# Local attention on one core: score banks by half of a head pair, norms of the queries in the exponential's scale, masks written by ACT

## The chip, the core and the metric

The kernel runs on one core of one Trainium2 chip. Its engines run side by side and are tied by semaphores alone: PE (matrix multiply, writes the PSUM banks), ACT, DVE and POOL (elementwise work), and SP, which issues DMAs. The metric is the device time of one execution in microseconds, the median of several runs.

## What is computed

A state space layer and a small network surround the part that matters here: two layers (DEPTH = 2) of local attention with a feed-forward block, over 4 x 1024 tokens of 128 numbers. Cut to the attention:

```python
q, k, v = split(shift_token(x) @ wqkv)          # 8 heads of 64
q = l2norm(q) * qs; k = l2norm(k) * ksc
q, k = rotary_xpos(q, k)                        # q * cos * scale + rotate_half(q) * sin * scale
# windows of 64 tokens; each sees its own window and the one before it
sim = einsum('bhwid,bhwjd->bhwij', q * 8.0, k_of_two_windows)
sim = where((i < j) | (i > j + 64) | (j == -1), -max, sim)
o = softmax(sim) @ v_of_two_windows
x = x + o @ wo
```

## The kernel before

**Tiles and steps.** A layer has 32 tiles of 128 tokens (two windows each). Every engine runs `pipeline` (L623): step n calls the engine's functions in a fixed order, each with its own lag, so that a function with lag 2 works on tile n - 2. Steps -1 to 4 are unrolled, steps 5 to 28 are a hardware loop of two steps a turn, the rest are unrolled. An engine executes strictly in this order, so a function that waits holds all behind it. Per step:

- PE (L708): `qk` (n), `turn_o` (n-3), `turn_qk` (n-1), `project` (n-3), `v` (n-1), `turn_p` (n-2), `scores` (n-1), `pv` (n-2).
- ACT (L756): `squares` (n), `turned_q` and `turned_k` (n-1), `rnorm` (n), `values` (n-1), `turned_p` (n-2), `exponentials` (n-1).
- DVE (L821): `outputs` (n-3), `rotated` (n-1), `turned_o` (n-3), `norms` (n), `residual` (n-3), `normed` (n), `cosines` (n), `maxima` (n-1).
- POOL (L840): `shifted` (n+1) copies the tokens of the next tile, `sines` (n).
- SP: two DMAs a tile carry the values into the order that even heads' windows need.

**The way of one tile.** PE makes queries and keys (L643, L644) in PSUM banks 0 and 1. ACT squares them (L732), DVE sums the squares per head (L777) and clamps the sum (L780), ACT takes the logarithm and the exponential of -1/2 of it (L737, L740), which is 1/norm. DVE refines this by one Newton step (L785, L787, L789) and multiplies all 1024 columns by it (L793, `normed`). DVE multiplies by the cosines (L800), POOL by the sines (L838), DVE adds the two (L807, `rotated`). PE transposes the result (L656) and ACT copies it out: queries at L715, keys at L719 and, once more, the half that the next tile needs too, at L720.

**Scores.** Two banks (4 and 5), one for each way w in which a window pairs with its neighbour. PE first writes the mask into each bank, as a matmul of the identity with the mask in bf16 (L664), and adds 32 small products of queries and keys (L672). DVE takes the negated maximum over each row of 128 (L819), and ACT applies exp(x + bias) to each of the eight blocks of 128 columns, the bias being that maximum (L751). Probabilities are transposed by PE (L680), copied by ACT (L745), multiplied with the values (L691), divided by their sum on DVE (L763, L766), transposed again (L699), copied (L772) and projected (L705).

L813 is the residual. Lines of other stages that are named below: L1157 and L1181 are ACT instructions of the last stage of the kernel.

Of the kernel before, what the change touches and what calls it, by code (L numbers as in the profile page):

```python
# [48 lines left out]
def shape_constants():  # L49
# [22 lines left out]
    first = np.concatenate([own, np.full((P, WIN), -1e38)], 1)  # L72
    even = np.concatenate([own, before], 1)
    odd = np.concatenate([before, own], 1)
    masks = np.stack([first] + [even] * (TPB - 1) + [odd], 1)
# [32 lines left out]
held qk_nw  # L108
# [4 lines left out]
def build(nc, a, out):  # L113
    with ExitStack() as ctx:
# [19 lines left out]
        maskb = sb("maskb", TPB + 1, P, dt=BF16)  # L134
# [45 lines left out]
        maskf = area(at + 3 * G * P, TPB + 1, P)  # L180
# [397 lines left out]
        KT = cut(2, PAIRS, 3, WIN)  # L578
# [9 lines left out]
        nrm = sb("nrm", 4, 2 * HEADS)  # L588
        mxs, rin = sb("mxs", 2 * PAIRS), sb("rin", HEADS)
# [49 lines left out]
        def pe_attention(pe, L):  # L639
            def qk(t, par):  # L640
                within(pe, s.hc, L, t + 1)
                within(pe, s.qk_n, L, t)
                pe.matmul(PS[:, 0, :], HC[:, par, :], wqkv[:, 0:INNER], start=True, stop=True)  # L643
                pe.matmul(PS[:, 1, :], HC[:, par, :], wqkv[:, INNER:2 * INNER], start=True, stop=True).then_inc(s.qk, 1)  # L644
# [14 lines left out]
            def scores(t, par):  # L659
                within(pe, s.qkT, L, t + 1)  # L660
                within(pe, s.ex, L, t)
                for w in range(2):
                    m = maskb[:, cols(t & 7, 1), :] if w == 0 else maskb[:, TPB:TPB + 1, :]
                    pe.matmul(PS[:, 4 + w, :], identb[:, :], m.to_broadcast([P, PAIRS, P]), start=True, stop=False, skip_group_check=True)  # L664


                for hp in range(PAIRS):
                    for w in range(2):
                        for e in range(2):
                            rows, o = slice(DH * e, DH * e + DH), WIN * (e ^ w)  # L670
                            k = KT[rows, par, hp, 0:2, :] if w == 0 else KT[rows, par, hp, 0:3:2, :]
                            x = pe.matmul(PS[o:o + WIN, 4 + w, hp * P:(hp + 1) * P], QH[rows, par, hp, w * WIN:w * WIN + WIN], k,  # L672
                                          start=False, stop=(hp == PAIRS - 1), skip_group_check=True)
                x.then_inc(s.sim, 1)
# [8 lines left out]
            def pv(t, par):  # L683
# [5 lines left out]
                for h in range(HEADS):  # L689
                    for w in range(2):  # L690
                        x = pe.matmul(PS[WIN * w:WIN * w + WIN, 6 + h // 4, (h % 4) * (DH + 1):(h % 4 + 1) * (DH + 1)],  # L691
                                      PTs[:, w * PAIRS + h // 2, (h % 2 ^ w) * WIN:(h % 2 ^ w) * WIN + WIN],
# [14 lines left out]

            pipeline(pe, TILES, TILES + 3, ((0, qk), (3, turn_o), (1, turn_qk), (3, project), (1, v), (2, turn_p), (1, scores), (2, pv)), 5, 12)  # L708


        def act_attention(act, L):
# [5 lines left out]
            def turned_k(t, par):  # L717
                kt = PS[:, 3, :].rearrange("p (h w q) -> p h w q", h=PAIRS, w=2)
                act.activation(KT[:, par, :, 0:3:2, :], kt, ACT.Copy)  # L719
                act.activation(KT[:, 1 - par, :, 1, :], kt[:, :, 1, :], ACT.Copy).then_inc(s.qkT, 1)  # L720

# [7 lines left out]
            def squares(t, par):  # L729
                within(act, s.qk, L, t + 1)  # L730
                within(act, s.qk_ssq, L, t)
                act.activation(SQ, PS[:, 0:2, :].rearrange("p j (h d) -> p j h d", h=HEADS), ACT.Square).then_inc(s.qk_sq, 1)  # L732

# [13 lines left out]
            def exponentials(t, par):  # L747
                within(act, s.mx, L, t + 1)
                within(act, s.pt, L, t - 1)
                for k in range(2 * PAIRS):  # L750
                    x = act.activation(EX[:, par, k, :], PS[:, 4 + k // PAIRS, (k % PAIRS) * P:(k % PAIRS + 1) * P], ACT.Exp, bias=mxs[:, k:k + 1])  # L751
                x.then_inc(s.ex, 1)

            hold(act, s.held)
            act.preload_act_table_set("natural_log_exp_and_others")
            pipeline(act, TILES, TILES + 3, ((0, squares), (1, turned_q), (1, turned_k), (0, rnorm), (1, values), (2, turned_p), (1, exponentials)), 5, 12)  # L756


        def dve_attention(dve, L):
# [22 lines left out]
            def normed(t, par):  # L782

                within(dve, s.qk_rn, L, t + 1)
                dve.tensor_tensor(nrm[:, 3, :], nrm[:, 2, :], nrm[:, 2, :], ALU.mult).then_inc(s.qk_nw, 1)  # L785
                within(dve, s.qk_nw, 3 * L, 3 * t + 1)
                dve.scalar_tensor_tensor(nrm[:, 3, :], nrm[:, 3, :], -0.5 * SS_SCALE, nrm[:, 0, :], ALU.mult, ALU.mult).then_inc(s.qk_nw, 1)  # L787
                within(dve, s.qk_nw, 3 * L, 3 * t + 2)
                dve.scalar_tensor_tensor(nrm[:, 3, :], nrm[:, 3, :], 1.5, nrm[:, 2, :], ALU.add, ALU.mult).then_inc(s.qk_nw, 1)  # L789
# [3 lines left out]
                dve.tensor_tensor(QN.rearrange("p j h d -> p (j h) d"), PS[:, 0:2, :].rearrange("p j (h d) -> p (j h) d", h=HEADS),  # L793
                                  nrm[:, 3, :].unsqueeze(2).to_broadcast([P, 2 * HEADS, DH]), ALU.mult).then_inc(s.qk_n, 1)

            def cosines(t, par):
                within(dve, s.qk_n, L, t + 1)
                within(dve, s.qk_rot, L, t)
# [16 lines left out]
            def maxima(t, par):  # L815
# [3 lines left out]
                dve.tensor_reduce(mxs[:, :], sc, AX_X, ALU.max, negate=True).then_inc(s.mx, 1)  # L819

# [3 lines left out]
        def pool_attention(pool, L):  # L824
# [9 lines left out]
            def sines(t, par):  # L834
                within(pool, s.qk_n, L, t + 1)
                within(pool, s.qk_rot, L, t)
# [7 lines left out]
        def sp_attention(sp, L):  # L844
            def even_values(t, par):
# [4 lines left out]
                for rows, of in ((slice(0, 64), par), (slice(64, 128), 1 - par)):  # L850
                    sp.dma_start(VE[rows, par, :, :], VO[rows, of, :, :]).then_inc(ve[par], 16)
# [607 lines left out]
```

## Time and profile before

| | |
|---|---|
| median of 3 runs | 1186.91 us (1185.19 to 1189.93) |
| profiled execution, its own time | 1192.93 us |
| its span, first to last instruction | 1191.1 us |
| busy over the span | PE 946.2, DVE 883.4, ACT 599.3, POOL 514.0 us |
| mean granted TensorE clock | 0.931 of full speed |
| attention, first layer | about 142 to 488 us, the feed-forward block after it to 572 us |

How to read it: a row of the timeline gives start and duration in us, engine, line, operation, output and input, how many instructions are merged, and in brackets how long the engine idled before it and what ended that. A row of the grouped view gives count, busy us in total, mean ns of one, and the idle time before the group. A row of the waits gives who waited for whom: us in total, times, the longest. A row of the windows view gives the stretch and its length, then the busy us of PE, PE's weight loads, DVE, ACT and POOL (instructions in brackets), the granted clock of PE, the DMA share and GB/s. Busy time is no limit by itself: what ends each wait decides.

### The profile page before, as it was taken

To read this page: it belongs to the slowest core of one execution; us is meant where nothing else is said; L and a number is where in the kernel's file an instruction comes from. 1 tells how busy PE (TensorE), PEld (TensorE's weight loads), DVE (VectorE), ACT (ScalarE), POOL (GpSimd) and SP (SyncE) were. 2 spreads that over 40 slices of the span, in tenths; PEclk is the share of its full clock that TensorE was granted. 3 is DMA by queue.
4 is the path that set the end of the run, shared out by engine and by line. 5 is a ranking of instruction groups with operands and counts; after the bars stand their busy time and mean duration, and the time that the engine had idled before them with its cause. 6 is when DMAs were issued, how large, how long until landed. Compare 5 with 4: busy or idle time off the path is not lost.

```text
span 1191.1 us, 23507 instructions
## 1 busy us (share of the span) xinstructions
PE 946.2 (79%) x7845; PEld 616.6 (52%) x7845; DVE 883.4 (74%) x1713; ACT 599.3 (50%) x1364; POOL 514.0 (43%) x455
## 2 busy tenths in 40 slices
PE   3357369988989888699589989898985996488886
PEld 2346236666666665444156666666664443465553
DVE  3976868888888886365478888888883663989970
ACT  4022636666666666122266666666663332256653
POOL 0999634333333332121133333333341210787870
PEclk9868779999999999599799999999998998699999
DMA  7222201111111111100011111111110000000000
GB/s 222 86 73 91 88 19 28 28 27 27 27 27 27 27 27 28 38 0 1 20 28 28 29 27 28 27 29 27 29 30 9 1 1 0 1 10 13 15 18 18
DMA packets 29075, 38.10 MB, mean 32 GB/s; under 512 B 10003, under 2 KB 17118, under 8 KB 28638
## 3 DMA queue, kind: packets, MB, share of 16 engines
q1 hardware_dynamic: 29022, 37.42, 11.7%
q8 instruction: 30, 0.49, 0.2%
q14 instruction: 23, 0.19, 0.1%
HBM read 18.27 MB, written 2.10 MB: 17 GB/s over the span
## 4 chain that ended last, share of the span: by engine, by line
DVE 31%; PE 23%; POOL 22%; ACT 12%; issue 10%; POOLq 1%; DMA 0%; DVEq 0%; ACTq 0%
POOL arena L838 18%; DVE arena L807 7%; DVE arena L793 7%; PE PS L656 6%; ACT arena L715 3%; ACT arena L719 2%; PE PS L1128 2%; PE PS L908 2%; PE PS L909 2%; PE PS L1087 1%; POOL arena L1334 1%; ACT nrm L740 1%; DVE nrm L789 1%; ACT arena L720 1%; ACT arena L335 1%
## 5 line engine op out<-in xcount | busy, mean ns | idle before, releaser
L838 POOL TENSOR_TENSOR arena<-arena,ropes 128x1024 f32<-128x1024 f32 x64 | 213.0, 3328 | 103.6 <-DVE arena L793 103.6
L751 ACT ACTIVATE arena<-PS,mxs 128x128 f32<-128x128 f32 x512 | 139.3, 383 | 166.9 <-DVE mxs L819 166.9
L828 POOL COPY arena<-XA 64x128 f32 (+1 forms) x64 | 18.3, 285 | 300.4 <-PE PS L649 275.8
L656 PE MATMUL PS<-ident,arena 128*128 128x128 f32 x512 | 72.5, 286 | 57.4 <-DVE arena L807 57.4
L656 PEld LDWEIGHTS PS<-ident,arena 128*128 128x128 f32 x512 | 56.9, 144 | 76.5 <-DVE arena L807 76.5
L807 DVE TENSOR_TENSOR arena<-arena 128x1024 f32<-128x1024 f32 x64 | 78.4, 1225 | 22.8 <-POOL arena L838 22.8
L643 PE MATMUL PS<-wqkv,arena 128*128 128x512 f32 x128 | 75.7, 674 | 19.6 <-DVE arena L793 12.7
L777 DVE TENSOR_REDUCE nrm<-arena 128x16 f32<-128x1024 f32 x64 | 78.1, 1220 | 15.5 <-ACT arena L732 12.9
L800 DVE TENSOR_TENSOR arena<-arena,ropes 128x1024 f32<-128x1024 f32 x64 | 78.4, 1226 | 11.7 <-DVE arena L793 11.2
L819 DVE TENSOR_REDUCE mxs<-PS 128x8 f32<-128x1024 f32 x64 | 77.9, 1217 | 6.7 <-PE PS L672 6.7
L732 ACT ACTIVATE arena<-PS 128x1024 f32<-128x1024 f32 x64 | 68.6, 1073 | 24.6 <-PE PS L644 24.6
L928 ACT ACTIVATE arena<-PS,b1c 128x512 f32<-128x512 f32 (+1 forms) x48 | 32.9, 686 | 94.7 <-PE PS L909 94.7
L793 DVE TENSOR_TENSOR arena<-PS,nrm 128x1024 f32<-128x1024 f32 x64 | 78.4, 1224 | 2.5
L1334 POOL TENSOR_TENSOR arena<-arena 128x1024 f32<-128x1024 f32 x32 | 68.5, 2165 | 23.4 <-issue 20.7
L680 PEld LDWEIGHTS PS<-ident,arena 128*128 128x128 f32 x512 | 56.6, 142 | 41.4 <-issue 41.4
L691 PE MATMUL PS<-arena 128*64 128x65 f32 x2048 | 74.6, 225 | 2.2 <-ACT arena L745 2.2
L691 PEld LDWEIGHTS PS<-arena 128*64 128x64 f32 x2048 | 65.8, 138 | 13.5 <-issue 10.7
L745 ACT ACTIVATE arena<-PS 128x1024 f32<-128x1024 f32 x64 | 65.5, 1024 | 13.9 <-PE PS L680 8.9
L705 PE MATMUL PS<-arena,wo 128*128 128x128 f32 x512 | 70.0, 281 | 3.1 <-DVE arena L772 3.1
L672 PE MATMUL PS<-arena 64*64 64x128 f32 x2048 | 70.7, 275 | 0.0
L672 PEld LDWEIGHTS PS<-arena 64*64 64x64 f32 x2048 | 55.2, 132 | 27.1 <-issue 27.1
L644 PE MATMUL PS<-wqkv,arena 128*128 128x512 f32 x128 | 68.9, 621 | 0.0
(226 smaller groups left out, 2091.2 us busy)
## 6 DMA issues: line engine op xcount, KB each, us to landing
arena<-arena SPq DMA_DIRECT2D x128, 130.0 KB, 2.3
XB<-in_L_ffn_up_weights SPq DMA_DIRECT2D x9, 512.0 KB, 3.7
XB<-in_L_ffn_down_weights SPq DMA_DIRECT2D x9, 512.0 KB, 3.6
arena<-in_L_attn_x SPq DMA_DIRECT2D x2, 1024.0 KB, 6.0
out_x<-arena SPq DMA_DIRECT2D x8, 256.0 KB, 2.3
wqkv<-in_L_ffn_wqkv SPq DMA_DIRECT2D x2, 768.0 KB, 5.1
ropec<-in_rope SPq DMA_DIRECT2D x1, 1024.0 KB, 6.7
wmod<-in_L_wmod SPq DMA_DIRECT2D x2, 384.0 KB
```

The lines of the kernel that those rows point to most:

```text
L643: pe.matmul(PS[:, 0, :], HC[:, par, :], wqkv[:, 0:INNER], start=True, stop=True)
L656: x = pe.transpose(PS[:, 2 + j, hp * P:(hp + 1) * P], QR[:, j, 2 * hp:2 * hp + 2, :], ident[:, :])
L672: x = pe.matmul(PS[o:o + WIN, 4 + w, hp * P:(hp + 1) * P], QH[rows, par, hp, w * WIN:w * WIN + WIN], k, start=False, stop=(hp == PAIRS - 1 ...
L691: x = pe.matmul(PS[WIN * w:WIN * w + WIN, 6 + h // 4, (h % 4) * (DH + 1):(h % 4 + 1) * (DH + 1)], PTs[:, w * PAIRS + h // 2, (h % 2 ^ w) * ...
L751: x = act.activation(EX[:, par, k, :], PS[:, 4 + k // PAIRS, (k % PAIRS) * P:(k % PAIRS + 1) * P], ACT.Exp, bias=mxs[:, k:k + 1])
L777: dve.tensor_reduce(nrm[:, 0, :], SQ.rearrange("p j h d -> p (j h) d"), AX_X, ALU.add).then_inc(s.qk_ss, 1)
L793: dve.tensor_tensor(QN.rearrange("p j h d -> p (j h) d"), PS[:, 0:2, :].rearrange("p j (h d) -> p (j h) d", h=HEADS), nrm[:, 3, :].unsquee ...
L800: dve.tensor_tensor(QC, QN, tab, ALU.mult).then_inc(s.qk_c, 1)
L807: dve.tensor_tensor(QR.rearrange(halves, x=2), QC.rearrange(halves, x=2), QS.rearrange(halves, x=2)[:, :, ::-1, :], ALU.add).then_inc(s.qk ...
L819: dve.tensor_reduce(mxs[:, :], sc, AX_X, ALU.max, negate=True).then_inc(s.mx, 1)
L838: pool.tensor_tensor(QS, QN, tab, ALU.mult).then_inc(s.qk_s, 1)
L1334: pool.tensor_tensor(QT[:, i, :, :].rearrange("p d (h e) -> p d h e", e=HD1), QKE[:, m % 2, i, 0:D].rearrange("p (h d) -> p d h", d=HD1).u ...
```

## The change

The masks are no longer put into the score banks by PE. ACT copies them there (`masked`, 1024 columns, both banks), as the last function of its step, for the tile whose scores come in the next step; PE's products then add to what is there. So that PE adds rather than overwrites, two matmuls per layer write both banks once at the layer's start. The banks now divide the scores by the half e of a head pair (even and odd heads), not by w. The masks become a table of eight instead of nine, whose rows differ between the two windows of a tile.

The queries are no longer multiplied by 1/norm. ACT copies them as they are (`queries`, 512 columns), `normed` on DVE handles the keys alone (512 columns), and 1/norm of the queries enters as the exponential's scale, a pointer operand for each head. The maxima are multiplied by it in a new small DVE instruction (8 columns) before they serve as bias, and 1/norm is kept for two tiles (`rqk`). The exponentials wait for that product (`mx_s`).

The transposed keys lie in a ring of four windows for each head pair, so that the second copy of `turned_k` goes. The value DMAs take other halves of the partitions, same sizes and number. `cosines` and `sines` wait for `qk_q` too, `qk` waits for `qk_q` of the tile before.

```diff
--- before.py
+++ after.py
...
@@ -575,7 +576,8 @@
         SQ, QN, QC, QS = (cut(2, HEADS, DH) for _ in range(4))
         assert cut.at >= TOK
         QH = cut(2, PAIRS, P)
-        KT = cut(2, PAIRS, 3, WIN)
+        KT = cut(PAIRS, 4, WIN)
+        cut(PAIRS * 2 * WIN)
         assert cut.at <= 2 * TOK
         QR = cut(2, HEADS, DH)
         cut(PAIRS * 2 * P)
@@ -585,8 +587,9 @@
         assert cut.at >= 3 * TOK
         VO = cut(2, HEADS, DH + 1)
         ON, OT = cut(HEADS, DH), cut(2, PAIRS, P)
-        nrm = sb("nrm", 4, 2 * HEADS)
-        mxs, rin = sb("mxs", 2 * PAIRS), sb("rin", HEADS)
+        nrm = sb("nrm", 3, 2 * HEADS)
+        mxs, mxr, rin = sb("mxs", 2 * PAIRS), sb("mxr", 2 * PAIRS), sb("rin", HEADS)
+        rqk = sb("rqk", 2, 2 * HEADS)
 
         HSG_AT = cut.at
         HSG, HNG, HFG = cut(2, BANK), cut(4, P), cut(2, BANK)
@@ -640,6 +643,7 @@
             def qk(t, par):
                 within(pe, s.hc, L, t + 1)
                 within(pe, s.qk_n, L, t)
+                within(pe, s.qk_q, L, t)
                 pe.matmul(PS[:, 0, :], HC[:, par, :], wqkv[:, 0:INNER], start=True, stop=True)
                 pe.matmul(PS[:, 1, :], HC[:, par, :], wqkv[:, INNER:2 * INNER], start=True, stop=True).then_inc(s.qk, 1)
 
@@ -658,18 +662,14 @@
 
             def scores(t, par):
                 within(pe, s.qkT, L, t + 1)
-                within(pe, s.ex, L, t)
-                for w in range(2):
-                    m = maskb[:, cols(t & 7, 1), :] if w == 0 else maskb[:, TPB:TPB + 1, :]
-                    pe.matmul(PS[:, 4 + w, :], identb[:, :], m.to_broadcast([P, PAIRS, P]), start=True, stop=False, skip_group_check=True)
-
-
+                within(pe, s.masked, L, t + 1)
+                hold(pe, s.held)
                 for hp in range(PAIRS):
                     for w in range(2):
+                        keys = slice(2 * par, 2 * par + 2) if w else (slice(0, 4, 3), slice(1, 3))[par]
                         for e in range(2):
-                            rows, o = slice(DH * e, DH * e + DH), WIN * (e ^ w)
-                            k = KT[rows, par, hp, 0:2, :] if w == 0 else KT[rows, par, hp, 0:3:2, :]
-                            x = pe.matmul(PS[o:o + WIN, 4 + w, hp * P:(hp + 1) * P], QH[rows, par, hp, w * WIN:w * WIN + WIN], k,
+                            rows, o = slice(DH * e, DH * e + DH), WIN * w
+                            x = pe.matmul(PS[o:o + WIN, 4 + e, hp * P:(hp + 1) * P], QH[rows, par, hp, o:o + WIN], KT[rows, hp, keys, :],
                                           start=False, stop=(hp == PAIRS - 1), skip_group_check=True)
                 x.then_inc(s.sim, 1)
 
@@ -689,7 +689,7 @@
                 for h in range(HEADS):
                     for w in range(2):
                         x = pe.matmul(PS[WIN * w:WIN * w + WIN, 6 + h // 4, (h % 4) * (DH + 1):(h % 4 + 1) * (DH + 1)],
-                                      PTs[:, w * PAIRS + h // 2, (h % 2 ^ w) * WIN:(h % 2 ^ w) * WIN + WIN],
+                                      PTs[:, h % 2 * PAIRS + h // 2, w * WIN:w * WIN + WIN],
                                       (VE, VO)[w][:, par, h, :], start=True, stop=True)
                 x.then_inc(s.pv, 1)
 
@@ -705,6 +705,8 @@
                     x = pe.matmul(PS[:, 7, 0:P], wo[:, hp, :], OT[:, par, hp, :], start=(hp == 0), stop=(hp == PAIRS - 1))
                 x.then_inc(s.wo_ps, 1)
 
+            for e in range(2):
+                pe.matmul(PS[:, 4 + e, :], identb[:, :], maskb[:, 0:1, :].to_broadcast([P, PAIRS, P]), start=True, stop=True)
             pipeline(pe, TILES, TILES + 3, ((0, qk), (3, turn_o), (1, turn_qk), (3, project), (1, v), (2, turn_p), (1, scores), (2, pv)), 5, 12)
 
 
@@ -716,8 +718,7 @@
 
             def turned_k(t, par):
                 kt = PS[:, 3, :].rearrange("p (h w q) -> p h w q", h=PAIRS, w=2)
-                act.activation(KT[:, par, :, 0:3:2, :], kt, ACT.Copy)
-                act.activation(KT[:, 1 - par, :, 1, :], kt[:, :, 1, :], ACT.Copy).then_inc(s.qkT, 1)
+                act.activation(KT[:, :, 2 * par:2 * par + 2, :], kt, ACT.Copy).then_inc(s.qkT, 1)
 
             def values(t, par):
                 within(act, s.v, L, t + 1)
@@ -731,6 +732,11 @@
                 within(act, s.qk_ssq, L, t)
                 act.activation(SQ, PS[:, 0:2, :].rearrange("p j (h d) -> p j h d", h=HEADS), ACT.Square).then_inc(s.qk_sq, 1)
 
+            def queries(t, par):
+                within(act, s.qk_s, L, t)
+                within(act, s.qk_c, L, t)
+                act.activation(QN[:, 0, :, :], PS[:, 0, :].rearrange("p (h d) -> p h d", h=HEADS), ACT.Copy).then_inc(s.qk_q, 1)
+
             def rnorm(t, par):
 
                 within(act, s.qk_ssq, L, t + 1)
@@ -745,15 +751,24 @@
                 act.activation(PTs, PS[:, 2:4, :].rearrange("p w (h q) -> p (w h) q", h=PAIRS), ACT.Copy).then_inc(s.ptT, 1)
 
             def exponentials(t, par):
-                within(act, s.mx, L, t + 1)
+                within(act, s.mx_s, L, t + 1)
                 within(act, s.pt, L, t - 1)
                 for k in range(2 * PAIRS):
-                    x = act.activation(EX[:, par, k, :], PS[:, 4 + k // PAIRS, (k % PAIRS) * P:(k % PAIRS + 1) * P], ACT.Exp, bias=mxs[:, k:k + 1])
+                    h = 2 * (k % PAIRS) + k // PAIRS
+                    x = act.activation(EX[:, par, k, :], PS[:, 4 + k // PAIRS, (k % PAIRS) * P:(k % PAIRS + 1) * P], ACT.Exp, bias=mxr[:, k:k + 1],
+                                       scale=rqk[:, par, h:h + 1])
                 x.then_inc(s.ex, 1)
+
+            def masked(t, par):
+                within(act, s.qk, L, t + 1)
+                within(act, s.ex, L, t)
+                hold(act, s.held)
+                act.activation(PS[:, 4:6, :].rearrange("p e (h k) -> p (e h) k", h=PAIRS), maskb[:, cols(t & 7, 1), :].to_broadcast([P, 2 * PAIRS, P]),
+                               ACT.Copy).then_inc(s.masked, 1)
 
             hold(act, s.held)
             act.preload_act_table_set("natural_log_exp_and_others")
-            pipeline(act, TILES, TILES + 3, ((0, squares), (1, turned_q), (1, turned_k), (0, rnorm), (1, values), (2, turned_p), (1, exponentials)), 5, 12)
+            pipeline(act, TILES, TILES + 3, ((0, squares), (1, turned_q), (1, turned_k), (0, rnorm), (0, queries), (1, values), (2, turned_p), (1, exponentials), (0, masked)), 5, 12)
 
 
         def dve_attention(dve, L):
@@ -782,19 +797,22 @@
             def normed(t, par):
 
                 within(dve, s.qk_rn, L, t + 1)
-                dve.tensor_tensor(nrm[:, 3, :], nrm[:, 2, :], nrm[:, 2, :], ALU.mult).then_inc(s.qk_nw, 1)
+                within(dve, s.ex, L, t - 1)
+                r = rqk[:, par, :]
+                dve.tensor_tensor(r, nrm[:, 2, :], nrm[:, 2, :], ALU.mult).then_inc(s.qk_nw, 1)
                 within(dve, s.qk_nw, 3 * L, 3 * t + 1)
-                dve.scalar_tensor_tensor(nrm[:, 3, :], nrm[:, 3, :], -0.5 * SS_SCALE, nrm[:, 0, :], ALU.mult, ALU.mult).then_inc(s.qk_nw, 1)
+                dve.scalar_tensor_tensor(r, r, -0.5 * SS_SCALE, nrm[:, 0, :], ALU.mult, ALU.mult).then_inc(s.qk_nw, 1)
                 within(dve, s.qk_nw, 3 * L, 3 * t + 2)
-                dve.scalar_tensor_tensor(nrm[:, 3, :], nrm[:, 3, :], 1.5, nrm[:, 2, :], ALU.add, ALU.mult).then_inc(s.qk_nw, 1)
+                dve.scalar_tensor_tensor(r, r, 1.5, nrm[:, 2, :], ALU.add, ALU.mult).then_inc(s.qk_nw, 1)
                 within(dve, s.qk_nw, 3 * L, 3 * t + 3)
                 within(dve, s.qk_s, L, t)
                 within(dve, s.qk_c, L, t)
-                dve.tensor_tensor(QN.rearrange("p j h d -> p (j h) d"), PS[:, 0:2, :].rearrange("p j (h d) -> p (j h) d", h=HEADS),
-                                  nrm[:, 3, :].unsqueeze(2).to_broadcast([P, 2 * HEADS, DH]), ALU.mult).then_inc(s.qk_n, 1)
+                dve.tensor_tensor(QN[:, 1, :, :], PS[:, 1, :].rearrange("p (h d) -> p h d", h=HEADS),
+                                  rqk[:, par, HEADS:].unsqueeze(2).to_broadcast([P, HEADS, DH]), ALU.mult).then_inc(s.qk_n, 1)
 
             def cosines(t, par):
                 within(dve, s.qk_n, L, t + 1)
+                within(dve, s.qk_q, L, t + 1)
                 within(dve, s.qk_rot, L, t)
                 tab = ropes[:, cols(t & 7, 1), 0:2, :].rearrange("p t j d -> p (t j) d").unsqueeze(2).to_broadcast([P, 2, HEADS, DH])
                 dve.tensor_tensor(QC, QN, tab, ALU.mult).then_inc(s.qk_c, 1)
@@ -817,6 +835,9 @@
                 within(dve, s.ex, L, t)
                 sc = PS[:, 4:6, :].rearrange("p w (h k) -> p (w h) k", h=PAIRS)
                 dve.tensor_reduce(mxs[:, :], sc, AX_X, ALU.max, negate=True).then_inc(s.mx, 1)
+                within(dve, s.mx, L, t + 1)
+                dve.tensor_tensor(mxr[:, :].rearrange("p (e h) -> p e h", e=2), mxs[:, :].rearrange("p (e h) -> p e h", e=2),
+                                  rqk[:, par, 0:HEADS].rearrange("p (h e) -> p e h", e=2), ALU.mult).then_inc(s.mx_s, 1)
 
             pipeline(dve, TILES, TILES + 3, ((3, outputs), (1, rotated), (3, turned_o), (0, norms), (3, residual), (0, normed), (0, cosines), (1, maxima)), 5, 12)
 
@@ -833,6 +854,7 @@
 
             def sines(t, par):
                 within(pool, s.qk_n, L, t + 1)
+                within(pool, s.qk_q, L, t + 1)
                 within(pool, s.qk_rot, L, t)
                 tab = ropes[:, cols(t & 7, 1), 2:4, :].rearrange("p t j d -> p (t j) d").unsqueeze(2).to_broadcast([P, 2, HEADS, DH])
                 pool.tensor_tensor(QS, QN, tab, ALU.mult).then_inc(s.qk_s, 1)
@@ -847,8 +869,10 @@
                 hold(sp, s.held)
                 within(sp, s.pv, L, t - 1)
                 hold(sp, s.held)
-                for rows, of in ((slice(0, 64), par), (slice(64, 128), 1 - par)):
-                    sp.dma_start(VE[rows, par, :, :], VO[rows, of, :, :]).then_inc(ve[par], 16)
+                first, second = slice(0, WIN), slice(WIN, P)
+                own, before = (first, second) if par == 0 else (second, first)
+                sp.dma_start(VE[own, par, :, :], VO[first, par, :, :]).then_inc(ve[par], 16)
+                sp.dma_start(VE[before, par, :, :], VO[second, 1 - par, :, :]).then_inc(ve[par], 16)
             for t in range(2):
                 even_values(t, t)
             with sp.Fori(0, TILES // 2 - 1) as q:
```

## Rows read from the trace of the kernel before

**Rows 1.** Windows view, a stretch of the first layer's attention.
```profile
250.00:350.00 100.00, 90.02 (x1013) 61.40 (x1012) 85.64 (x132) 64.70 (x162) 39.05 (x30) 1.00 0.12 27
```

**Rows 2.** Waits between 250 and 450 us, 20 steps.
```profile
ACT arena L751 <- DVE mxs L819: 52.5, 20, 2.6
...
DVE arena L807 <- POOL arena L838: 5.4, 20, 0.3
...
DVE nrm L777 <- ACT arena L732: 2.5, 11, 0.2
```

**Rows 3.** Timeline of DVE, two steps.
```profile
255.92 1.22 DVE L819 TENSOR_REDUCE mxs<-PS 128x8 f32<-128x1024 f32 x1
...
265.92 1.22 DVE L819 TENSOR_REDUCE mxs<-PS 128x8 f32<-128x1024 f32 x1
...
270.30 1.22 DVE L777 TENSOR_REDUCE nrm<-arena 128x16 f32<-128x1024 f32 x1 [0.23 <-ACT arena L732]
271.55 0.17 DVE L780 TENSOR_SCALAR nrm<-nrm 128x16 f32<-128x16 f32 x1
...
272.39 0.17 DVE L785 TENSOR_TENSOR nrm<-nrm 128x16 f32<-128x16 f32 x1 [0.21 <-ACT nrm L740]
272.60 0.17 DVE L787 SCALAR_TENSOR_TENSOR nrm<-nrm 128x16 f32<-128x16 f32 x1
...
273.09 1.22 DVE L793 TENSOR_TENSOR arena<-PS,nrm 128x1024 f32<-128x1024 f32 x1
274.55 1.23 DVE L800 TENSOR_TENSOR arena<-arena,ropes 128x1024 f32<-128x1024 f32 x1 [0.23 <-DVE arena L793]
275.69 1.22 DVE L819 TENSOR_REDUCE mxs<-PS 128x8 f32<-128x1024 f32 x1
```

**Rows 4.** Timeline of ACT, the same step.
```profile
267.17 2.18 ACT L751 ACTIVATE arena<-PS,mxs 128x128 f32<-128x128 f32 x8 [2.63 <-DVE mxs L819]
269.19 1.08 ACT L732 ACTIVATE arena<-PS 128x1024 f32<-128x1024 f32 x1
270.65 0.60 ACT L715 ACTIVATE arena<-PS 128x512 f32<-128x512 f32 x1 [0.39 <-PE PS L656]
...
271.62 0.39 ACT L720 ACTIVATE arena<-PS 128x256 f32<-128x256 f32 x1
271.88 0.23 ACT L737 ACTIVATE nrm<-nrm 128x16 f32<-128x16 f32 x1
272.14 0.22 ACT L740 ACTIVATE nrm<-nrm 128x16 f32<-128x16 f32 x1
```

**Rows 5.** Instructions grouped by line and shape, whole span.
```profile
L751 ACT ACTIVATE arena<-PS,mxs 128x128 f32<-128x128 f32 x512 | 139.3, 383 | 166.9 <-DVE mxs L819 166.9
...
L745 ACT ACTIVATE arena<-PS 128x1024 f32<-128x1024 f32 x64 | 65.5, 1024 | 13.9 <-PE PS L680 8.9
...
L766 DVE TENSOR_TENSOR arena<-PS,rin 128x512 f32<-128x512 f32 x64 | 44.2, 691 | 5.7 <-DVE rin L763 4.1
...
L664 PE MATMUL PS<-maskb,identb 128*128 128x512 bf16 x80 | 27.7, 379 | 0.6 <-ACT arena L720 0.6
L1157 ACT ACTIVATE arena<-PS,arena 128x128 f32<-128x128 f32 x64 | 24.1, 457 | 32.3 <-POOL arena L1315 32.3
...
L1181 ACT ACTIVATE arena<-PS 128x128 f32<-128x128 f32 x8 | 2.3, 285 | 10.1 <-PE PS L1088 10.1
```

**Rows 6.** The page's DMA issues, the value DMAs of the attention.
```profile
arena<-arena SPq DMA_DIRECT2D x128, 130.0 KB, 2.3
```

**Rows 7.** Windows view, the first layer's fill and its drain.
```profile
162.00:172.00 10.00, 6.49 (x48) 3.23 (x47) 6.09 (x8) 5.25 (x15) 3.90 (x3) 0.84 0.12 27
...
465.00:475.00 10.00, 8.30 (x96) 6.18 (x94) 3.88 (x6) 4.63 (x12) 0.00 (x0) 0.83 0.13 28
```

**Rows 8.** Timeline of PE at the end of the first layer's attention.
```profile
457.63 1.06 PE L705 MATMUL PS<-arena,wo 128*128 128x128 f32 x8
...
467.13 1.87 PE L705 MATMUL PS<-arena,wo 128*128 128x128 f32 x8
```

More of the change, by code:

```diff
@@ L71, in shape_constants @@
     before = np.where(c >= i, 0.0, -1e38)
[L72 to L75, printed above, removed]
+    second = np.concatenate([before, own], 1)
+    late = p[:, None] >= WIN
+    first, even, odd = (np.where(late, second, np.concatenate(x, 1))
+                        for x in ((own, np.full((P, WIN), -1e38)), (own, before), (before, own)))
+    masks = np.stack([first, odd] + [even, odd] * (TPB // 2 - 1), 1)
     chan = p[:, None] // CH == np.arange(CG)[None, :]
@@ L107 @@
 bu_t bu_y bd_t bd_y bias_w bb_t bb_y bb_sel bb_ps wc_ps wc wd_ps wd bcol
-held qk_nw
+held qk_nw qk_q mx_s masked
 """.split()
@@ L133, in build @@
         ropec = sb("ropec", TPB, 4, DH)
-        maskb = sb("maskb", TPB + 1, P, dt=BF16)
+        maskb = sb("maskb", TPB, P, dt=BF16)
         chan, srow = sb("chan", CG), sb("srow", P)
@@ L179, in build @@
         bwr, cmp = area(0, 2, 4 * HIDDEN // 2, of=XB), area(2 * HIDDEN * 2, 2, HIDDEN, of=XB)
-        maskf = area(at + 3 * G * P, TPB + 1, P)
+        maskf = area(at + 3 * G * P, TPB, P)
         places, taken = [], 0
```

## Prediction

> **What bounds the kernel now.** I read, in this order, the windows view, the waits, the DVE and ACT timelines of one step, and the instructions grouped by shape. In a quiet stretch of the attention stage no engine is full: PE is busy 90 of 100 us, DVE 86, ACT 65, POOL 39, with PE's clock at 1.00, which is its 2.4 GHz level [rows 1]. So the stage is a ring of waits between engines, and the work is to find the ring. It turns once a step. DVE's maxima (L819) start at 255.92, 265.92 and 275.69 [rows 3], so a step takes (275.69 - 255.92)/2 = 9.885 us. There are 32 steps a layer and two layers.
>
> Two rings are nearly equally long. The POOL ring is: rotated keys and queries (L807) waits for POOL's sines (L838), which wait for `normed` (L793), which waits for ACT's `rnorm`, which stands behind `turned_q` and `turned_k` on ACT. Its mark is the wait of L807 on L838 in every step, 0.27 us each [rows 2]. The ACT ring is: maxima, eight exponentials, the squares of the next tile, `norms`, `rnorm`, `normed`, `cosines`, maxima. Its mark is that L777 waits for the squares of L732 in 11 of 20 steps, by at most 0.2 us [rows 2]. The reader should add up this second ring from the timelines [rows 3, 4], because nearly all that the change adds lies on it:
> maxima start to first exponential 1.25 (265.92 to 267.17); exponentials to squares 2.02 (to 269.19); squares to norms 1.11 (to 270.30); norms to its clamped sum 1.42 (to the end of L780, 271.72); to the logarithm 0.16 (271.88); to L785 0.51; to normed 0.70; to cosines 1.46; to the next maxima 1.14. The sum is 9.77, the length of this very step. In this step it has no slack; the steps between last 10.00 us (255.92 to 265.92 [rows 3]) and leave it 0.23.
>
> **The change part by part**, as what each part adds to that ring.
>
> *Two PE matmuls with the masks go* (L664, 0.38 us each [rows 5]): 0.59 us of PE. PE is in neither ring with its scores: the maxima start back to back with the cosines [rows 3], so they do not wait for the scores. This saves nothing.
>
> *`normed` on DVE halves*, 1024 to 512 columns. L766 is the same operation at that size, 0.69 against 1.23 us [rows 3, 5]: -0.54. The queries' half goes to ACT as a copy of 512 columns behind `rnorm`, about 0.6 us as L715 is [rows 4]. It starts no later than about 0.4 us after the second nrm activation starts and ends about 1 us after it; `normed` ends later than that (0.25 + 0.70 + 0.69 after it), so the copy is hidden. Its cover is those small DVE operations; were they gone it would cost up to 0.6. The additional wait on `qk_q` stands in front of the cosines and the sines. The cosines start 0.23 us after `normed` ends [rows 3] with two waits; a third I put at +0.07, between 0 and 0.15.
>
> *`turned_k` loses its second copy* (L720): the logarithm then no longer starts 0.16 us behind the clamped sum but right behind it, 0.04: -0.12 on the ACT ring. On the POOL ring it saves 0.26 (L720 to L737 [rows 4]).
>
> *A small DVE product comes between the maxima and the exponentials.* It depends on the maxima, and a dependent operation of that size costs from start to start 0.21 us (L785 to L787 [rows 3]). +0.21, bounds 0.17 and 0.4, if the wait is slow to issue. It also pushes the outputs on DVE by 0.2 us, which the wait of L807 on POOL absorbs.
>
> *Each exponential gets a second pointer operand, the scale.* The rows price it. At 128 columns out of PSUM, L1181 without a pointer takes 285 ns, L751 with one 383, L1157 with two 457 [rows 4, 5]. Eight of L751 last 2.18 us, so they start 0.257 us apart. L1157 runs in groups of four: 24.1 us over 16 groups is 1.506 us a group, so (1.506 - 0.457)/3 = 0.350 apart. The eight then last 7 x 0.350 + 0.457 = 2.91 us, +0.73. The lower bound is +0.5, the step from none to one pointer (0.257 less 0.285 - 0.09 of overlap, eight times), and the upper +0.9.
>
> *The masks become an ACT copy of 1024 columns into the score banks, queued between the exponentials and the next squares.* This is the largest term and the part on the wrong engine. The trace has no ACT instruction that writes PSUM. L745 copies 1024 columns in 1.02 us, L732 takes 1.07 [rows 4, 5]; the columns alone, from L745 less L715 (1.024 - 0.597 over 512), need 0.85. I take 1.02, overlapped by 0.09 with what follows: +0.93, bounds 0.77 and 1.0. The copy also waits until the last exponential has ended, where the squares now start 0.16 us before that (267.17 + 2.18 against 269.19 [rows 4]), and its wait then issues with a computed column, as the cosines do: 0.23 us. Together +0.39, bounds 0.2 and 0.5. Behind it in ACT's queue are the squares, then `turned_q`, `turned_k` and `rnorm`, and so DVE's norms, PE's scores and POOL's sines all wait for it. The Trainium skill (ScalarE: Activation LUTs, "Step-by-step: what each stage is for") says that PSUM is the lower-latency destination for this engine. No row here shows such a write. By it the copy would lie nearer to its lower bound, some 0.1 us a step or 6 us in all below my sum.
>
> *The rest*: the value DMAs keep number and size, and another partition order for them has no row that prices it; they land in 2.3 us [rows 6] and have most of a step for it. The two seeding matmuls at a layer's start lie under its first waits. The ring of keys changes addresses only. All are taken at 0.
>
> **Sum for one step**: 9.77 - 0.54 + 0.07 - 0.12 + 0.21 + 0.73 + 0.93 + 0.39 = 11.44 us, against a mean of 9.885: +1.56. The POOL ring gets shorter by itself (-0.54 - 0.26), and is now held by ACT: `turned_q` cannot start before the squares end. Both rings thus hang on ACT. From their shares in [rows 1] of 9.885 us, with these terms, DVE is busy 8.1 us and ACT 8.3 of 11.4, so neither is full. The ring is complete in 30 steps a layer: 60 x 1.56 = 93.6 us. The second step still waits for a slow PE at the layer's start, and the first draining step keeps only the exponentials' and the product's share: about 1.5 a layer, 3 in all. Sum +97 us. The profiled execution took 1192.93 us around a span of 1191.1, so it becomes 1290. It lies 6 us above the median of the runs, 1186.91, so on that basis **1284 us**. The bounds of the terms add to about -0.6 and +0.7 a step if all go one way; half of that gives the forecast's own range, 1264 to 1306.
>
> **Rivals.**
> *PE loses its clock.* In the layer's drain PE idles, its clock falls to 0.83 over ten us [rows 7], and project (L705) goes from 1.06 to 1.87 us [rows 8]. After the change PE has 8.3 us of work (0.90 x 9.885 - 0.59) in 11.4, and waits twice by over a microsecond: for `turned_k` and for `turned_p`. If the level falls to 1.2 GHz there, pv and the next qk take about 2.9 us longer. They have about 2.3 us before they delay turn_o and so DVE's `turned_o` ahead of the norms: +0.65 a step, 1284 + 40 = 1324 if in every step. Against it: slowed, PE works without a gap again, and in the layer's fill, where PE has gaps too, the clock left its lower level (0.84 over ten us [rows 7]) and reached 1.00. The Trainium skill (TensorE: Matmul & The Clock Gate, "A second HAM failure mode: psum-queue depth-cycling") tells of a kernel whose PE idled shortly between groups of matmuls and kept losing and regaining its full clock; by that rule this rival comes true.
> *ACT's additions are cheap*: the second pointer is hidden by the overlap and the copy needs only its 0.85 us. Then -0.73 and -0.17 a step, +0.66: 1187 + 40 + 3 = 1230. Against it are L1157's own starts.
> *Faster*, the other side: ACT is idle 2.6 us before the exponentials (52.5 us in 20 steps [rows 2]). If the maxima ran early enough for the additions to sit in that idle time, the POOL ring alone would decide, at 9.885 - 0.54 - 0.26 + 0.07 = 9.15 a step: 1187 - 0.73 x 60 = 1143. It decides if the way from the exponentials to the norms has over 1.5 us of slack. It has at most 0.23 [rows 3], and the idle time is ahead of the exponentials, not behind them.
> *No effect* is the change failing to move any bound: the terms would have to cancel, for which the halved `normed` is too small by 1.5 us.
>
> **How the numbers follow.** Forecast 0.66; PE's clock 0.19; cheap ACT 0.10; faster 0.03; no effect 0.02. The predicted time is the forecast's. Its range and most of the clock rival make up the range: 1254 to 1324; it leaves out the far end of each. A measurement of this kernel can tell about 0.5% from no change. Slower by over that is 0.95, within it 0.02, faster 0.03.
>
> **What would show it.** In the changed profile: maxima some 11.4 us apart; `normed` at 0.69; exponentials of 0.46 to 0.48 us, eight in 2.9; a row of about 1.0 us for the mask copy, right behind them, and the squares right behind that; norms waiting for the squares in every step, about 1.5 us; no wait of L807 on POOL above 0.3; PE's clock near 1.00. I am wrong if the maxima are less than 11 us apart, if norms do not wait for the squares, or if PE's matmuls of 512 columns double their time in mid-stage.

## The result and the profile after

The changed kernel takes **1331.88 us** (median of 4 runs, 1324.56 to 1335.42) against 1186.05 us before, a ratio of 1.1204 (95% interval 1.1158 to 1.1251). Slower was forecast, with 1284 us, 8.2% above the 1186.91 known then, and a range of 1254 to 1324. The loss is 146 us, half as much again as the 97 us forecast, and the time lies above the range.

The profiled execution took 1335.19 us around a span of 1332.2. Its busy totals are ACT 713.8 us (114 more than before), DVE 905.8 (22 more), PE 943.7 and POOL 515.8 (both within 3 us of before). None of them says why the kernel is 12% slower. The windows view, the same stretch as in [rows 1]:

```profile
250.00:350.00 100.00, 70.70 (x791) 47.61 (x791) 73.22 (x117) 67.65 (x143) 31.73 (x25) 1.00 0.09 21
```

All but ACT are less busy, and PE's clock is at 1.00. The waits between 250 and 450 us, now over 16 or 17 steps, answer to [rows 2]:

```profile
ACT arena L758 <- DVE mxr L839: 54.8, 17, 3.2
POOL arena L860 <- DVE arena L810: 44.6, 17, 2.7
DVE nrm L792 <- ACT arena L733: 40.8, 16, 2.6
...
ACT nrm L743 <- DVE nrm L795: 8.3, 16, 0.5
```

L792 is `norms`, L733 the squares: DVE waits 2.6 us for them in every step, where L777 waited 0.2 us in every other one. The wait of `rotated` for POOL has left the list. So the ring of ACT is the only one left. The timeline of DVE for one step, to be read against [rows 3]:

```profile
296.55 1.22 DVE L837 TENSOR_REDUCE mxs<-PS 128x8 f32<-128x1024 f32 x1
297.80 1.06 DVE L839 TENSOR_TENSOR mxr<-mxs,rqk 128x8 f32<-128x8 f32 x1
...
299.15 0.69 DVE L781 TENSOR_TENSOR arena<-PS,rin 128x512 f32<-128x512 f32 x1 [0.17 <-DVE rin L778]
299.76 1.22 DVE L825 TENSOR_TENSOR arena<-arena 128x1024 f32<-128x1024 f32 x1
...
304.05 1.22 DVE L792 TENSOR_REDUCE nrm<-arena 128x16 f32<-128x1024 f32 x1 [2.48 <-ACT arena L733]
305.31 0.17 DVE L795 TENSOR_SCALAR nrm<-nrm 128x16 f32<-128x16 f32 x1
...
306.01 0.17 DVE L802 TENSOR_TENSOR rqk<-nrm 128x16 f32<-128x16 f32 x1
...
306.67 0.69 DVE L810 TENSOR_TENSOR arena<-PS,rqk 128x512 f32<-128x512 f32 x1
307.59 1.23 DVE L818 TENSOR_TENSOR arena<-arena,ropes 128x1024 f32<-128x1024 f32 x1 [0.23 <-DVE arena L810]
308.74 1.22 DVE L837 TENSOR_REDUCE mxs<-PS 128x8 f32<-128x1024 f32 x1
309.99 1.07 DVE L839 TENSOR_TENSOR mxr<-mxs,rqk 128x8 f32<-128x8 f32 x1
```

And the timeline of ACT, to be read against [rows 4]:

```profile
298.90 2.90 ACT L758 ACTIVATE arena<-PS,mxr,rqk 128x128 f32<-128x128 f32 x8 [3.22 <-DVE mxr L839]
302.05 1.03 ACT L766 ACTIVATE PS<-maskb 128x1024 f32 x1 [0.25 <-issue]
303.01 1.01 ACT L733 ACTIVATE arena<-PS 128x1024 f32<-128x1024 f32 x1
...
305.51 0.22 ACT L743 ACTIVATE nrm<-nrm 128x16 f32<-128x16 f32 x1 [0.52 <-DVE nrm L795]
305.76 0.22 ACT L746 ACTIVATE nrm<-nrm 128x16 f32<-128x16 f32 x1
```

A step is 308.74 - 296.55 = 12.19 us. Put beside the forecast, leg by leg:

| leg of the ring | forecast us | measured us |
|---|---|---|
| maxima start to first exponential | 1.46 | 2.35 |
| exponentials, and the wait ahead of the mask copy | 3.14 | 3.15 |
| mask copy to squares | 0.93 | 0.96 |
| squares to norms | 1.11 | 1.04 |
| norms to the clamped sum | 1.42 | 1.43 |
| to the logarithm | 0.04 | 0.03 |
| to the first Newton step, and to normed | 0.51 + 0.70 | 0.50 + 0.66 |
| normed to cosines | 0.99 | 0.92 |
| cosines to maxima | 1.14 | 1.15 |
| sum | 11.44 | 12.19 |

One leg is off: the product of 8 columns, L839, takes 1.06 us. L802, of the same engine and operation on 16 columns, takes 0.17. POOL's row tells where to look: its sines, L860, run from 307.63 for 3.41 us, to 311.04, and L839 ends at 311.06.

```profile
307.63 3.41 POOL L860 TENSOR_TENSOR arena<-arena,ropes 128x1024 f32<-128x1024 f32 x1 [2.49 <-DVE arena L810]
```

The maxima themselves end at 309.96, over a microsecond before the product does. What the exponentials wait for last is the way over the cosines, POOL's sines and the product.

### The profile page after: what moved, and what is told of

It is laid out like the page before. It is cut to its first block and busy times, and to the rows that moved or that the text cites. A ratio compares the mean times of both kernels' runs of the same rounds, so it can differ in the third digit from the quotient of the medians.

```text
span 1332.2 us, 23637 instructions
## 1 busy us (share of the span) xinstructions
PE 943.7 (71%) x7721; PEld 615.9 (46%) x7721; DVE 905.8 (68%) x1777; ACT 713.8 (54%) x1428; POOL 515.8 (39%) x455
## 5 line engine op out<-in xcount | busy, mean ns | idle before, releaser
L758 ACT ACTIVATE arena<-PS,mxr,rqk 128x128 f32<-128x128 f32 x512 | 185.9, 468 | 202.0 <-DVE mxr L839 202.0
L860 POOL TENSOR_TENSOR arena<-arena,ropes 128x1024 f32<-128x1024 f32 x64 | 215.6, 3368 | 193.8 <-DVE arena L810 193.8
L792 DVE TENSOR_REDUCE nrm<-arena 128x16 f32<-128x1024 f32 x64 | 78.1, 1220 | 158.3 <-ACT arena L733 158.1
L680 PE MATMUL PS<-ident,arena 128*128 128x128 f32 x512 | 70.7, 283 | 79.8 <-ACT arena L721 79.8
L680 PEld LDWEIGHTS PS<-ident,arena 128*128 128x128 f32 x512 | 57.6, 145 | 131.3 <-issue 131.3
L660 PE MATMUL PS<-ident,arena 128*128 128x128 f32 x512 | 71.8, 284 | 35.4 <-DVE arena L825 35.4
L647 PE MATMUL PS<-wqkv,arena 128*128 128x512 f32 x128 | 74.7, 667 | 11.8 <-DVE arena L810 10.0
L660 PEld LDWEIGHTS PS<-ident,arena 128*128 128x128 f32 x512 | 56.2, 143 | 54.5 <-DVE arena L825 54.5
L699 PE MATMUL PS<-ident,arena 128*128 128x128 f32 x256 | 43.4, 294 | 50.4 <-DVE arena L781 50.3
L699 PEld LDWEIGHTS PS<-ident,arena 128*128 128x128 f32 x256 | 27.7, 144 | 99.3 <-DVE arena L781 99.3
L766 ACT ACTIVATE PS<-maskb 128x1024 f32 (+1 forms) x64 | 65.8, 1028 | 13.5 <-issue 12.0
L733 ACT ACTIVATE arena<-PS 128x1024 f32<-128x1024 f32 x64 | 64.5, 1007 | 15.3 <-PE PS L648 15.3
```

The lines of the kernel that those rows point to most:

```text
L660: x = pe.transpose(PS[:, 2 + j, hp * P:(hp + 1) * P], QR[:, j, 2 * hp:2 * hp + 2, :], ident[:, :])
L680: x = pe.transpose(PS[:, 2 + k // PAIRS, (k % PAIRS) * P:(k % PAIRS + 1) * P], EX[:, par, k, :], ident[:, :])
L792: dve.tensor_reduce(nrm[:, 0, :], SQ.rearrange("p j h d -> p (j h) d"), AX_X, ALU.add).then_inc(s.qk_ss, 1)
L860: pool.tensor_tensor(QS, QN, tab, ALU.mult).then_inc(s.qk_s, 1)
```

## The experiments

Three theories for L839: (A) it reads two operands from SBUF, is held while a POOL instruction that began earlier reads SBUF, and ends with that; (B) its strided operands cost it; (C) it waits for the maxima's own write. Then the sizes of the other terms, each taken back alone.

**Contiguous operands.** The maxima are written in the order of heads, so the product has no stride:

```diff
-dve.tensor_reduce(mxs[:, :], sc, AX_X, ALU.max, negate=True)
+dve.tensor_reduce(mxs[:, :].rearrange("p (h e) -> p e h", e=2), sc.rearrange("p (e h) k -> p e h k", e=2), AX_X, ALU.max, negate=True)
...
+dve.tensor_tensor(mxr[:, :], mxs[:, :], rqk[:, par, 0:HEADS], ALU.mult)
```

> The changed kernel, with the small product of the maxima (L839, 1.06 us a row where the same size elsewhere takes 0.17) on contiguous operands: the maxima are written in the order of heads, so that no operand has a stride. Theory A (the product has two SBUF inputs and is held until POOL's sines, which began before it, end): its row stays 1.06 us and ends with POOL's row, steps stay 12.19 us apart, time within 1% of the changed kernel's 1332 us. Theory B (the strided operands of an 8-column instruction cost it): the row falls to 0.17 us and the steps to 11.3 us, time about 1278 us.

Measured: 1326.56 us in one run. The timelines of DVE and POOL:

```profile
311.88 1.07 DVE L839 TENSOR_TENSOR mxr<-mxs,rqk 128x8 f32<-128x8 f32 x1
```
```profile
309.52 3.40 POOL L859 TENSOR_TENSOR arena<-arena,ropes 128x1024 f32<-128x1024 f32 x1 [2.49 <-DVE arena L810]
```

The row stays and again ends with POOL's (312.95 and 312.92). B falls.

**Half the sines.** The queries' sine part is left out, so the output is another.

```diff
-pool.tensor_tensor(QS, QN, tab, ALU.mult)
+pool.tensor_tensor(QS[:, 1:2, :, :], QN[:, 1:2, :, :], tab, ALU.mult)
```

> The changed kernel with POOL's sines on the keys' half alone (512 of 1024 columns; the queries' sine part is left out, so the output is another). DVE's instructions are untouched. Theory A (held until POOL ends): the sines' row falls from 3.4 to about 2.3 us and ends as the maxima end, so the product's row falls to 0.17-0.2 us, a step to about 11.3 us, the time to about 1278 us. Theory B (the operands' strides) and theory C (the product waits for the maxima's own write): the row stays 1.06 us and the step 12.2 us, since the sines themselves are off the ring.

Measured: 1272.78 us in one run. DVE, then POOL:

```profile
308.59 1.22 DVE L837 TENSOR_REDUCE mxs<-PS 128x8 f32<-128x1024 f32 x1
309.85 0.17 DVE L839 TENSOR_TENSOR mxr<-mxs,rqk 128x8 f32<-128x8 f32 x1
```
```profile
307.53 2.28 POOL L860 TENSOR_TENSOR arena<-arena,ropes 128x512 f32<-128x512 f32 x1 [2.73 <-DVE arena L810]
```

POOL ends at 309.81, the maxima end at 309.81, and the product, untouched itself, takes 0.17 us. No other instruction on DVE or ACT was touched. C falls and A stands.

**The product on ACT.**

```diff
-dve.tensor_tensor(mxr[:, :]..., mxs[:, :]..., rqk[:, par, 0:HEADS]..., ALU.mult).then_inc(s.mx_s, 1)
+act.activation(mxr[:, :], mxs[:, :], ACT.Copy, scale=rqk[:, par, 0:1]).then_inc(s.mx_s, 1)
```

> The changed kernel with the product moved from DVE to ACT: one ACT copy of 8 columns with the norm of the first head as scale pointer for all heads (a softmax does not depend on its shift). It prices the product. Theory A: ACT is not held by POOL, the copy takes about 0.3 us, the exponentials start 1.55 us after the maxima instead of 2.35, the step is 11.4 us, time 1284 us (the prediction's own figure, in which the product was to cost 0.2). If another term of the sum were the missing one, the time would stay above 1310.

Measured: 1284.44 us (1278.42 to 1287.48), ratio 1.0807 (1.0764 to 1.085). DVE's and ACT's timelines:

```profile
299.94 1.22 DVE L839 TENSOR_REDUCE mxs<-PS 128x8 f32<-128x1024 f32 x1
...
311.37 1.22 DVE L839 TENSOR_REDUCE mxs<-PS 128x8 f32<-128x1024 f32 x1
```
```profile
301.19 0.30 ACT L755 ACTIVATE mxr<-mxs,rqk 128x8 f32<-128x8 f32 x1 [2.12 <-DVE mxs L839]
301.53 2.90 ACT L760 ACTIVATE arena<-PS,mxr,rqk 128x128 f32<-128x128 f32 x8
```

(In this kernel L839 is the maxima.) The exponentials start 1.59 us after them and a step is 11.43 us. With the one leg at about the length it had in the forecast (1.46), the kernel takes the time that was forecast. That it does so within 1 us is luck in part: this leg is 0.13 us longer than forecast and the others together 0.14 shorter. Moving the product out of POOL's way gains 47 us, after paying for the copy on ACT.

**The masks back on PE.**

```diff
-act.activation(PS[:, 4:6, :]..., maskb[:, cols(t & 7, 1), :].to_broadcast([P, 2 * PAIRS, P]), ACT.Copy)
+for e in range(2):
+    pe.matmul(PS[:, 4 + e, :], identb[:, :], maskb[:, cols(t & 7, 1), :].to_broadcast([P, PAIRS, P]), start=True, stop=False, skip_group_check=True)
```

> The changed kernel with the masks back on PE (two matmuls a step ahead of the scores), everything else as changed. My ring of ACT says the mask copy and the wait ahead of it cost 0.96 + 0.25 us in every step, less 0.1 of overlap lost: step 11.1 us, time about 1262 us (1250 to 1275). The rival, that the copy hides in ACT's idle time: time stays at 1332.

Measured: 1252.40 us (1251.62 to 1253.18), ratio 1.054 (1.0518 to 1.0562). The squares follow the exponentials at once, 2.76 us after their start, where they follow 4.11 us after it in the changed kernel:

```profile
308.52 2.90 ACT L757 ACTIVATE arena<-PS,mxr,rqk 128x128 f32<-128x128 f32 x8 [3.30 <-DVE mxr L831]
311.28 1.06 ACT L732 ACTIVATE arena<-PS 128x1024 f32<-128x1024 f32 x1
```

The masks on ACT cost 79 us, a little more than the expectation's 70. PE gets its two matmuls back, and no cost of them shows.

**The norms back on DVE**, with no copy of the queries, no product and no scale:

```diff
-dve.tensor_tensor(QN[:, 1, :, :], PS[:, 1, :]..., rqk[:, par, HEADS:]..., ALU.mult)
+dve.tensor_tensor(QN..., PS[:, 0:2, :]..., rqk[:, par, :]..., ALU.mult)
...
-x = act.activation(EX[:, par, k, :], ..., ACT.Exp, bias=mxr[:, k:k + 1], scale=rqk[:, par, h:h + 1])
+x = act.activation(EX[:, par, k, :], ..., ACT.Exp, bias=mxs[:, k:k + 1])
```

> The changed kernel with the norms back on DVE: normed multiplies all 1024 columns, no copy of the queries, no product, no scale in the exponentials; masks still by ACT. By the ring of ACT: exponentials 1.25 us after the maxima instead of 2.35, eight of them in 2.18 instead of 2.90, normed 0.54 longer: step 12.19 - 1.10 - 0.72 + 0.54 = 10.9 us, time about 1255 us (1245 to 1268). If the product were merely a small part, it would stay above 1290.

Measured: 1251.34 us (1249.41 to 1256.16), ratio 1.0541 (1.05 to 1.0582). ACT:

```profile
308.28 2.17 ACT L751 ACTIVATE arena<-PS,mxs 128x128 f32<-128x128 f32 x8 [3.02 <-DVE mxs L828]
310.70 1.03 ACT L758 ACTIVATE PS<-maskb 128x1024 f32 x1 [0.25 <-issue]
311.67 1.01 ACT L732 ACTIVATE arena<-PS 128x1024 f32<-128x1024 f32 x1
```

So the second half of the change costs 81 us, where the ring has 1.10 + 0.72 - 0.54 = 1.28 us a step. Each half costs about what the ring says, and they add: 79 + 81 = 160 us, against 155 between the changed kernel and the next one, which lacks both.

**The ring of keys alone**: both edits above together.

> Only the ring of keys and the new division of the banks: masks on PE and norms on DVE as before, so it differs from the kernel before by the missing second key copy (and the order of blocks and partitions). By the rings: POOL ring -0.26 us, ACT ring -0.12 us a step, so a step of about 9.7 us against 9.885 and 1176 to 1184 us, 0.3 to 1% faster than before. The rival, that the new key addresses or partition orders of the DMAs cost something themselves, gives the time of before or more, and would have been part of the loss.

Measured: **1176.80 us** (1174.65 to 1182.39, six runs) against 1187.53 on the same chip, ratio 0.9915 (0.9884 to 0.9946). It is the fastest version here, ahead of both kernels. Its logarithm no longer stands behind a second key copy:

```profile
304.32 0.60 ACT L715 ACTIVATE arena<-PS 128x512 f32<-128x512 f32 x1 [0.39 <-PE PS L659]
304.81 0.59 ACT L719 ACTIVATE arena<-PS 128x512 f32<-128x512 f32 x1
305.42 0.22 ACT L736 ACTIVATE nrm<-nrm 128x16 f32<-128x16 f32 x1
```

Three maxima on DVE, for the length of its steps:

```profile
347.82 1.22 DVE L820 TENSOR_REDUCE mxs<-PS 128x8 f32<-128x1024 f32 x1
...
357.53 1.22 DVE L820 TENSOR_REDUCE mxs<-PS 128x8 f32<-128x1024 f32 x1
...
367.14 1.22 DVE L820 TENSOR_REDUCE mxs<-PS 128x8 f32<-128x1024 f32 x1
```

The steps last 9.71 and 9.61 us by turns, 9.66 in the mean, as expected (9.7). The new key addresses, the division of the banks and the DMAs' partition order were not tried one by one, but together they cost nothing that shows.

**Cosines behind maxima**, on top of the previous kernel:

```diff
-((3, outputs), (1, rotated), (3, turned_o), (0, norms), (3, residual), (0, normed), (0, cosines), (1, maxima))
+((3, outputs), (1, cosines), (1, rotated), (3, turned_o), (0, norms), (3, residual), (0, normed), (1, maxima))
```

> The kernel of the previous run with the cosines moved on DVE behind the maxima and outputs, so that POOL's sines come first to the shared SBUF inputs. Theory A (whoever starts first, DVE with two SBUF inputs or POOL, holds the other until its end): the sines' row falls from 3.35 to about 2.2 us, what L1334 takes for the same shape, and the cosines start only when the sines end or their row grows. The step stays within 0.2 us of the previous run's, because rotated still needs both. Theory C (POOL's instruction is slow by itself on this table): the sines stay at 3.35 us.

Measured: 1193.75 us (1190.44 to 1197.24), ratio 1.0045 (1.0025 to 1.0066). POOL, then DVE:

```profile
302.93 2.36 POOL L839 TENSOR_TENSOR arena<-arena,ropes 128x1024 f32<-128x1024 f32 x1 [0.75 <-DVE arena L794]
```
```profile
303.32 1.22 DVE L820 TENSOR_REDUCE mxs<-PS 128x8 f32<-128x1024 f32 x1 [0.66 <-PE PS L672]
304.46 0.20 DVE L762 RECIPROCAL rin<-PS 128x8 f32<-128x8 f32 x1
304.69 0.69 DVE L765 TENSOR_TENSOR arena<-PS,rin 128x512 f32<-128x512 f32 x1
305.30 1.22 DVE L801 TENSOR_TENSOR arena<-arena,ropes 128x1024 f32<-128x1024 f32 x1
```

The sines fall from 3.3 to 2.36 us when no cosines run beside them, and three DVE instructions that read PSUM run beside them unhindered. So about a microsecond of the sines' row in the kernel before was a wait for the cosines. The cosines start at 305.30, where the sines end (305.29), but DVE comes to them from the outputs just then without idling, so this run does not test whether POOL holds them. The 2.36 us are also 0.2 more than L1334 takes; why is open. The kernel is slower than the one it builds on, by 17 us (1193.75 against 1176.80): the maxima now wait 0.66 us for PE's scores, and `rotated` comes straight behind the cosines, 3.28 us after the maxima's start, where it came 2.33 us after it (301.91 against 299.58). The bound of 0.2 us a step was just exceeded: steps alternate between 9.82 and 9.96 us.

**The mask copy behind the key copy**, in the changed kernel:

```diff
-((0, squares), (1, turned_q), (1, turned_k), (0, rnorm), ..., (1, exponentials), (0, masked))
+((0, squares), (1, turned_q), (1, turned_k), (1, masked), (0, rnorm), ..., (1, exponentials))
```

> The changed kernel with ACT's mask copy moved from ahead of the squares to behind turned_k of the next step, where ACT idles 0.5 us for the clamped sum. The copy still takes 1.03 us. By the ring: 0.96 + 0.25 us leave the way from the exponentials to the squares, about 0.3 come in ahead of the logarithm: step 11.3 us, time about 1278 us (1265 to 1290). If the work on ACT counted and not its place, the time would stay at 1332.

Measured: 1274.98 us (1271.16 to 1279.25), ratio 1.074 (1.0696 to 1.0784). The copy itself is about as long as ever, 1.09 us:

```profile
305.79 0.64 ACT L717 ACTIVATE arena<-PS 128x512 f32<-128x512 f32 x1
306.27 0.65 ACT L721 ACTIVATE arena<-PS 128x512 f32<-128x512 f32 x1
306.75 1.09 ACT L766 ACTIVATE PS<-maskb 128x1024 f32 x1
307.69 0.28 ACT L743 ACTIVATE nrm<-nrm 128x16 f32<-128x16 f32 x1
```

The same work in another place of ACT's order is worth 57 us, and now costs 23 us over the kernel with its masks on PE (1274.98 against 1252.40). It was its place between the exponentials and the squares that cost, more than its length.

## Why the prediction missed

- **The step that failed** is the term "a small DVE product comes between the maxima and the exponentials: +0.21, bounds 0.17 and 0.4". It was mis-sized: it measures +1.10 (2.35 against 1.25). I priced it by L785 and L787, which start while POOL is idle. L839 starts while POOL's sines run, and ends with them. 0.89 us more in 60 steps is 53 us, less 0.14 a step or 8 us by which other legs came out shorter, which makes 1284 into 1329; 3 us stay without an account. The product on ACT gave 1284.44. The path was wrong with it: the forecast had the exponentials follow the maxima, and POOL's sines off this ring, where POOL now decides when the exponentials start.
- None of the prediction's signs of being wrong came true: it named maxima less than 11 us apart, and none for a step longer than forecast. Norms wait 2.6 us for the squares, where it had about 1.5.
- The rows that could have told it were in the trace before. L1334 has the shape of the sines, 128x1024 from SBUF, and takes 2.15 us in the median where L838 takes 3.33. And L405, on 4 columns, varied sevenfold while POOL ran its weight composition (minimum, median, maximum in ns). Its longest one ends within 0.02 us of a POOL row, and so does L789 within 0.03, at 0.24 instead of 0.17 us, in the very step that the prediction added up:

```profile
L838 POOL TENSOR_TENSOR arena<-arena,ropes 128x1024 f32<-128x1024 f32 x64 | 213.0, 3328 | 103.6 <-DVE arena L793 103.6
L1334 POOL TENSOR_TENSOR arena<-arena 128x1024 f32<-128x1024 f32 x32 | 68.5, 2165 | 23.4 <-issue 20.7 <-DVE arena L1285 2.6
```

```profile
L405 DVE TENSOR_SCALAR gtmp<-gtmp x4: 169/759/1249, 41.3 to 47.6; 128x4 f32<-128x4 f32 x4
```

```profile
41.29 1.27 POOL L304 TENSOR_TENSOR wu<-XB 128x512 f32<-128x512 f32 x1
41.33 1.25 DVE L405 TENSOR_SCALAR gtmp<-gtmp 128x4 f32<-128x4 f32 x1
...
272.74 0.28 POOL L828 COPY arena<-XA 64x128 f32 x1 [4.53 <-PE PS L649]
272.81 0.24 DVE L789 SCALAR_TENSOR_TENSOR nrm<-nrm 128x16 f32<-128x16 f32 x1
```

- L405 reads one operand from SBUF, not two. So an instruction with two operands is not the only kind that is held; which others are, no run here sorts out.

- The Trainium skill (SBUF — State Buffer, "Who interferes with whom") says that a DVE instruction with two SBUF inputs contends with a GpSimd instruction that reads SBUF, and that whichever starts first makes the other wait to its end. Three runs here agree: the product is held for 0.9 us with the full sines and free with half of them, and the sines take 2.36 us without the cosines beside them, where they take 3.35 when the cosines start just ahead.
- **Scale pointer**, forecast 2.91 us for the eight exponentials: 2.90. Right. **Mask copy**, 0.93 with a wait of 0.23 ahead: 0.96 and 0.25. Right. The prediction names the Trainium skill (ScalarE: Activation LUTs, "Step-by-step: what each stage is for") for PSUM as the lower-latency destination, and estimates 0.1 us of gain from it. The copy takes 1.03 us, as L745 does from PSUM into SBUF at 1.02; L1185, an exponential of that size from SBUF into SBUF, takes 1.06. So a gain of 0.1 us does not show. **Normed** at 0.69, **queries' copy** hidden (it ends at 306.46, `normed` at 307.36), **second key copy** worth 0.12 on this ring: right. The third wait ahead of the cosines (+0.07) costs nothing.
- **Two PE matmuls save nothing**: right.
- That the product's push on DVE would be absorbed by the wait for POOL: `rotated` now starts right behind the outputs (299.76) with no wait for POOL; no cost of it shows on the ring, which is ACT's.
- **PE's clock** as a rival: it stayed at 1.00 in mid-stage. With PE at 71% the rival did not come true, and what the Trainium skill (TensorE: Matmul & The Clock Gate, "A second HAM failure mode: psum-queue depth-cycling") tells of another kernel, a full clock lost and regained between groups of matmuls, did not happen in this stretch. **Cheap ACT** falls with the eight exponentials at 2.90 us and the copy at 1.03, **faster** and **no effect** with the result.
- The range ended at 1324 because that was the clock rival's time. The forecast's own range ended at 1306, because the price of the product was bounded only by instructions that ran in a quiet moment. The bounds of the terms add to -0.69 and +0.62 a step, not -0.6 and +0.7; that changes nothing here.

## What to carry to other kernels

Put an added instruction on the ring of waits before asking what its engine has free: ACT was idle 2.6 us a step in the kernel before, and 1 us of copying still cost the full microsecond (79 us in all, and 23 in another place), because the idle time lay on the other side of the exponentials. Price a small instruction by rows that run beside the same neighbours; on DVE, ask whether it reads two operands from SBUF while POOL runs, for then its price was here the rest of POOL's instruction, and look in the trace for short instructions of its kind that end together with POOL's. And try the parts of a change alone: its least noticed part, the key copy that went away, was the one worth keeping.

## What the runs showed of the hardware

- A DVE product of 8 columns takes 0.17 us alone and 1.06 us behind a POOL instruction of 1024 columns, ending within 0.03 us of it. A TENSOR_SCALAR of 4 columns with one operand took 0.17 us in one place and 1.25 us in another, ending within 0.02 us of a POOL instruction. A DVE reduce, a reciprocal and a product with one operand in PSUM (1.22, 0.20 and 0.69 us) beside the same POOL instruction were not slowed.
- POOL's product of 1024 columns takes 2.36 us with no DVE product from SBUF beside it, and 3.35 to 3.41 us when DVE's cosines started 0.04 to 0.08 us ahead.
- A second pointer operand adds 85 ns to an exponential of 128 columns (383 to 468 ns), and eight in a row last 2.90 instead of 2.18 us.
